# Moving the weight, table and id loads of an eight-core transformer layer to other places in one DMA queue's order

## What was changed

SyncE fetches the second group's ids before it issues any weight load. It then loads `w_k`, `w_q`, `w_v` and `mu`. The three feed-forward weights (256 KB each) and the position table `avt` (1024 KB) become a step `late` at 12.4 of the timetable. In SyncE's order this is behind the first group's six `q_load`s and behind the first of the second group's two `k_third`s (11.95), and ahead of the second one (13.29). The fetches of the third and fourth group keep their places.

```diff
--- before.py
+++ after.py
@@ -99,6 +99,7 @@
     value=((60.095, 92.556, 148.732, 160.137), (0.55, 0.55, 0.375, 4.4), 2),
     value_out=((59.844, 88.68, 157.284, 170.582), (0.35, 0.249, 0.32, 2.2), 2),
     store=((55.982, 94.511, 135.051, 168.374), (0.284, 0.284, 0.241, 2.54), 2),
+    late=((12.4,), (0,), 1),
     pair=((-47.365,), (0,), 1),
     cut=((-22.755,), (0.015,), 3),
     omu=((-5.067,), (0,), 1),
@@ -381,13 +382,19 @@
             for b in range(GB):
                 sp.wait_ge(words_in[b], 16)
                 apart(sp)
-            for name, dst, src in (("wk", w_k, wk), ("wq", w_q, wq), ("wv", w_v, wv), ("wr", w_r, wr_t),
-                                   ("wfk", w_fk, wk_t), ("wfv", w_fv, wv_t)):
-                load(dst[:, :].rearrange("p (c n) -> p c n", c=CT), src.rearrange("(c p) n -> p c n", p=P),
-                     weights_in[name])
+            def weights(*named):
+                for name, dst, src in named:
+                    load(dst[:, :].rearrange("p (c n) -> p c n", c=CT), src.rearrange("(c p) n -> p c n", p=P),
+                         weights_in[name])
+
+            fetch(1)
+            weights(("wk", w_k, wk), ("wq", w_q, wq), ("wv", w_v, wv))
             load(mus[:, :], mu, weights_in["mu"])
 
-            load(avt[:, :], bass.AP(ev_wide.tensor, 0, [[HD, P], [1, S * HD]]), avt_in)
+            def late(g):
+
+                weights(("wr", w_r, wr_t), ("wfk", w_fk, wk_t), ("wfv", w_fv, wv_t))
+                load(avt[:, :], bass.AP(ev_wide.tensor, 0, [[HD, P], [1, S * HD]]), avt_in)
 
             def parts_to_dram(g, e, dram, use, out_done, in_done):
 
@@ -472,7 +479,7 @@
                 sp.dma_start(out[g, :, HALF * i:HALF * (i + 1), :],
                              half_of(h2[g % 2], i).rearrange("p (b n) -> p b n", b=HALF)).then_inc(stored[g % 2], 16)
 
-            run(dict(fetch=lambda g: past(g) and fetch(g), q_third=q_third, k_third=k_third,
+            run(dict(fetch=lambda g: past(g, 2) and fetch(g), late=late, q_third=q_third, k_third=k_third,
                      k_load=k_load, q_load=q_load,
                      orel_load=orel_load, weigh_rel_out=weigh_rel_out, store=store))
```

## What the kernel has to compute

```python
h = word_emb[ids] + pos_emb + type_emb[types]
h = norm(h) * gamma + beta
x = layernorm(h)
q, k, v = x @ Wq, x @ Wk, x @ Wv                # per head, 16 x 16
rel = clip(l - m, -64, 64) + 64
logits = (q @ k.T + q . Ek[rel] + k . Eq[rel] + Eq[rel] . Ek[rel]) / 4
attn = softmax(logits)
h = h + attn @ v + attn . Ev[rel]
x = layernorm(h); prev = x shifted by one token
r = sigmoid((mu_r * x + (1 - mu_r) * prev) @ W_r.T)
key = square(relu((mu_k * x + (1 - mu_k) * prev) @ W_k.T))
out = h + r * (key @ W_v.T)
```

## Where the time went without the edit

| | |
|---|---|
| device time, 3 runs | 342.92 us (340.41 to 344.01) |
| device time of the profiled execution | 341.35 us |
| its span, slowest core | 339.6 us |
| spans of the 8 cores | 332.8 to 339.6 us |
| TensorE matmul busy | 278.0 us (82%) |
| VectorE busy | 225.9 us (67%) |
| ScalarE busy | 166.4 us (49%) |
| GpSimd busy | 127.3 us (37%) |
| share in the chain that ended last | PE 53%, DMA 19%, DVE 9%, issue 8%, SPq 5% |

### Profiler output for the unedited kernel

The page is one execution under the profiler, slowest core; times in us unless marked ns, Lnnn a source line. Parts: engine busy times, 40 slices in busy tenths (PEclk is TensorE's granted clock), DMA queues, the critical chain, the costliest instruction groups (busy, mean ns, idle before and its releaser), DMA issues.

```text
span 339.6 us, 9648 instructions; the slowest of 8 cores (332.8 to 339.6 us)
## 1 busy us (share of the span) xinstructions
PE 278.0 (82%) x3810; PEld 233.8 (69%) x3810; DVE 225.9 (67%) x880; ACT 166.4 (49%) x306; POOL 127.3 (37%) x132
## 2 busy tenths in 40 slices
PE   0485524799994899699999998999989999988394
PEld 0352324777983797288888885799878899876383
DVE  5947755477761376999749659888116999544863
ACT  5025314534553385144765681667457545744242
POOL 5115110048772412676648107663100497400200
PEclk9998959699998799899999999999999999999597
DMA  6742797005588042124981340259617000024011
GB/s 147 176 151 62 175 195 177 14 2 156 143 182 145 4 66 64 61 63 126 238 134 35 70 92 2 90 161 188 123 22 149 23 1 2 4 29 98 2 61 63
DMA packets 24266, 31.38 MB, mean 92 GB/s; under 512 B 10811, under 2 KB 20667, under 8 KB 22558
## 3 DMA queue, kind: packets, MB, share of 16 engines
q1 hardware_dynamic: 23454, 28.67, 37.5%
q0 software_dynamic: 768, 2.10, 2.8%
HBM read 20.28 MB, written 10.49 MB: 91 GB/s over the span
## 4 chain that ended last, share of the span: by engine, by line
PE 53%; DMA 19%; DVE 9%; issue 8%; SPq 5%; POOL 3%; ACT 2%; DVEq 0%; POOLq 0%; ACTq 0%
PE ps L959 17%; PE ps L980 7%; PE ps L973 7%; PE ps L1071 7%; PE ps L1122 5%; PE ps L1098 4%; DMA orel<-o_dram 4%; DMA o_dram<-split 4%; DMA idty<-in_ids 3%; PE ps L1058 3%; DMA q_dram<-split 3%; DVE rq L842 2%; PE ps L1045 2%; DMA qs<-q_dram 2%; SPq L453 2%
## 5 line engine op out<-in xcount | busy, mean ns | idle before, releaser
L547 POOL TENSOR_TENSOR rq<-rq,mx 128x512 f32<-128x512 f32 x64 | 66.3, 1050 | 57.4 <-DVE mx L842 57.2
L842 DVE CUSTOM_DVE_ANT_0 rq<-ps,rq 128x128 f32<-128x128 f32 x256 | 57.5, 282 | 6.5 <-PE ps L959 6.4
L642 ACT ACTIVATE rk<-ps 128x512 f32<-128x512 f32 x64 | 40.8, 649 | 32.6 <-PE ps L959 32.4
L564 ACT ACTIVATE split<-ps 128x512 bf16<-128x512 f32 (+1 forms) x48 | 28.0, 594 | 40.7 <-DVE ps L811 17.5
L1071 PE MATMUL ps<-ks,qs 96*128 96x128 bf16 x256 | 40.9, 294 | 5.7 <-DVE mx L842 4.9
L959 PE MATMUL ps<-ident,rk 128*128 128x128 f32 x256 | 39.7, 277 | 0.0
L519 POOL TENSOR_TENSOR rstd<-veps,neghalf 128x2 f32<-128x2 f32 x24 | 18.2, 759 | 56.4 <-DVE veps L780 56.4
L959 PE MATMUL ps<-ident,rq 128*128 128x128 f32 x256 | 38.5, 274 | 0.3 <-ACT rk L642 0.2
L564 ACT ACTIVATE rq<-ps 128x512 f32<-128x512 f32 x47 | 25.3, 603 | 26.5 <-PE ps L1045 26.5
L1071 PEld LDWEIGHTS ps<-ks,qs 96*128 96x128 bf16 x256 | 27.2, 116 | 15.8 <-issue 8.5
L1045 PE MATMUL ps<-ks,eqw 99*128 99x64 bf16 x512 | 21.3, 201 | 14.1 <-DMA ks<-k_dram 10.0
(11 more groups left out here) (99 smaller groups left out, 506.1 us busy)
## 6 DMA issues: line engine op xcount, KB each, us to landing
k_dram<-split SPq DMA_DIRECT2D x8, 384.0 KB, 3.3
ks<-k_dram SPq DMA_DIRECT2D x8, 384.0 KB, 5.2
q_dram<-split SPq DMA_DIRECT2D x8, 384.0 KB, 4.5
qs<-q_dram SPq DMA_DIRECT2D x8, 384.0 KB, 6.6
ks<-k_dram SPq DMA_DIRECT2D x8, 256.0 KB, 7.1
qs<-q_dram SPq DMA_DIRECT2D x8, 256.0 KB, 8.2
o_dram<-split SPq DMA_DIRECT2D x16, 128.0 KB, 3.7
orel<-o_dram SPq DMA_DIRECT2D x4, 512.0 KB, 4.3
```

The source lines that it names most:

```text
L547: gps.tensor_tensor(part_, part_, mx[:, GB * u:GB * (u + 1)].unsqueeze(2).broadcast_to([P, GB, S]), ALU.subtract).then_inc(centred, 1)
L564: return nc.scalar.activation(dst, src, ACT.Copy)
L642: nc.scalar.activation(pt5[:, u].rearrange("p x b y -> p b x y"), ps[bank][:, :].rearrange("p (b x y) -> p b x y", b=GB, y=2), ACT.Exp, sc ...
L842: ins = vec.tensor_tensor_reduce(out=rq3[:, n, :], in0=ps[bank][:, b * S:(b + 1) * S], in1=rq3[:, n, :], scale=1.0, scalar=LOWEST, op0=ALU ...
```

## Measured

The edit saved 1.2% of the run time.

| | before | after |
|---|---|---|
| profiled execution, device time | 341.35 us | 340.67 us |
| its span, slowest core | 339.6 us | 338.9 us |
| mean of the 8 spans | 337.2 us | 333.0 us |
| chain that ended last | PE 53%, DMA 19%, DVE 9% | PE 55%, DMA 16%, DVE 10% |

The ratio of the kernel after to the kernel before is 0.9881, with a 95% interval of 0.9836 to 0.9925, from 16 executions of each. On 342.92 us that is 338.8 us, or 4.1 us less. In 10 of the 16 executions after, some cores showed a mean granted clock (the share of TensorE's full clock that the chip allowed) under 0.9; the ratio leaves disturbed executions out, so that five remain after, and with all of them in, the median after is the longer one, 343.48 us against 341.78.

What follows compares the result with a forecast made beforehand. Until the first products of queries and keys, a chain of transfers was taken to bound the start. Sum: 342.9 - 4.1 (earlier start) + 1.5 (late loads) = 340.3 us, range 337.6 to 343.2.

Steps and rivals of the forecast that it cites:

- The start gains 4.1 us: At the start, with the ids ahead of the weights, the first group's `k_dram` write leaves about 4.1 us earlier.
- The trip over DRAM to the first logits moves with it: After the first group's `k_dram` write, the trip over DRAM to the first logits moves by the same 4.1 us.
- Both waits go, and the smaller counts: Before the first `k_dram` write, VectorE goes on 4.05 us earlier, SyncE about 4.3; the smaller gain, about 4.1, counts.
- The late loads give 1.5 us back: Between the second group's `k_dram` writes, 1.79 MB joins the queue for about 7.5 us; 1 to 2 us lost, 1.5 summed.
- The other side, 346.3 us: At the second group's keys, the whole 7.5 us of late loads delays them: 342.9 - 4.1 + 7.5 = 346.3 us.

## Afterwards

### Why the prediction was right, and which term was off

Predicted were 340.3 us (337.6 to 343.2); the ratio of 0.9881 puts the kernel at 338.8. It was in the range, but 1.5 us faster than the likeliest case. By the interval of the ratio the gain is 2.6 to 5.6 us, and the sum had 2.6.

The main cause is this. Before the change the second group's ids landed at 24.9 us, behind 2.5 MB of weights and table in SyncE's queue. Two engines had a step that needs these ids in front of the first group's key path: VectorE the cast of the ids, SyncE the third group's fetch, which waits for the second group's gathered words. With both steps put behind the first group's keys, and the second group's ids, the weights and the table left where they were, the kernel took 0.989 (0.9793 to 0.9987) of the time before, and its mean core span (over cores with a mean granted clock of at least 0.9) fell by 3.7 us (0.5). The whole change took 0.9881.

- *The start gains 4.1 us.* Right. The first `k_dram` write moved by 4.00 us on the mean of eight cores (32.84 to 28.84). The Trainium skill says in "DMA: Bandwidth & Descriptors", section "Queues, rings and completion order", that on each DMA engine the descriptors are consumed in ring order. The trace agrees: a 4 KB fetch took 9.36 us to land behind all weights and the table, 3.1 us behind three weights and 1.7 us in front of them.
- *The trip over DRAM to the first logits moves with it.* Nearly. 0.5 us were lost on the way: the first `q_dram` write moved by 4.13 us, the first `qs` load behind it by 3.45, and the first group's product with `ekw` by 3.54.
- *Both waits go, and the smaller counts.* Right that both had to go, wrong in how they combine. With SyncE's wait alone taken away, the product with `ekw` started 2.2 us earlier, and the mean core span fell by 1.9 us; with VectorE's alone, 0.8 and 0.8 us; with both, 4.0 and 3.7 us. The write to DRAM goes in two halves, and a wait that ends earlier for the first half already helps.
- *The late loads give 1.5 us back.* This is the term that came out too large, as far as the runs can tell. Against the whole change, the kernel that fetches the ids first but keeps all loads at the start had mean core spans of 331.9 (0.35) against 332.5 us (0.25). That is 0.65 us with a standard error of 0.43, between two sets of runs, and tells the cost neither from nothing nor surely from 1.5 us. The queue did lose what was charged: from the second group's first `k_dram` write to its last `ks` load it took 20.7 us on the mean of eight cores, against 19.2 both before and with the ids first and no late load. On cores 0 to 3 the write behind the late loads landed only after 13.1 to 14.4 us, and SyncE, which comes to the load that needs it after some 12.3, waited for it. But TensorE did not wait for all of it. The second group's first product with `eqw` started 46.8 us behind the first group's product with `ekw`, against 46.5 before, 45.9 with the ids first and no late load, and 46.8 with neither wait and no late load, each good to about 0.7 us. So what was off is the step that handed a delay in the queue on to TensorE in full: 1.5 us there became something between nothing and 1 us at that product.
- *The other side, 346.3 us, with all 7.5 us of late loads delaying the keys.* It did not come: the last `ks` load of the second group was 2.25 us earlier than before, and its first product with `eqw` 3.24 us earlier.

One thing the prediction did not see: the two parts of the change were doing the same work. With the ids put first and nothing loaded late, `k_dram` left at 28.8 us; with the loads late and the ids behind three weights, at 28.9; with both, at 28.8. The ids only have to land before VectorE comes to their cast at 21.3 us, and behind three weights they land at 15.8. Moving 1.79 MB into the middle of the kernel bought nothing further that the core spans show.

What stays open is the exact cost of the late loads. The kernel built to show it, with neither wait and the late loads, had low granted clocks in every execution. Nor does any run show why the write behind the late loads landed so differently by core, after 13.1 to 14.4 us on cores 0 to 3 and 7.3 to 9.9 on cores 4 to 6.

### What to carry to other kernels

When an engine's first real work starts late, look at what its fixed order puts in front, and at what a small transfer stands behind. A 4 KB load behind 2.5 MB costs little by itself and 4 us once two engines wait for it. Take away one such wait at a time: here one alone gave 2.2, the other 0.8, and both together 4.0 us at the first group's product. Where a timetable allows it, moving the step that waits is the smaller change: it moved no large load and gained as much. And check whether two parts of a change each remove the same wait before paying for both.

### What the runs showed that I had not expected

- How often TensorE's granted clock fell differed by kernel. Some cores had a mean under 0.9 in 10 of 16 executions of the whole change, 6 of 10 with the ids first and no late loads, and all 5 and 4 with late loads and the ids behind three weights. It was 5 of the 32 of the kernel before that ran beside the experiments, 3 of 10 with VectorE's wait alone gone, and, with the loads in place, none of 10 with SyncE's wait gone and none of 4 with both waits gone. With all executions counted, the whole change had a median of 343.48 us and these last two kernels 338.97 and 338.42. In the kernel with neither wait and the late loads, core 4 was granted 0.81 from 67 to 104 us, where the kernel without the late loads had 1.00; TensorE was busy for 35.73 of 37 us with 407 matmuls there, against 33.23 us with 440. Why, no run here shows; the kernels that had it most are those whose second ids land early.
- The DMA queues of core 4 moved 385 GB/s together in a slice of 2.75 us at 85 us, beside at most 252 GB/s while the weights load at the start of the kernel before.
- Eight cores with the same work differ: the spans of one execution ran from 329.4 to 338.9 us at granted clocks of 0.935 to 0.950.
